# Moving VectorE's row work, shifting projections by one batch and alternating single steps in a fused attention kernel

**Trace summary.** One profiled execution on the slowest core, in us unless ns is written; L12 is line 12 of the kernel. 1 busy time (PEld: TensorE's weight loads), 2 busy tenths in 40 slices (PEclk: granted clock), 3 DMA queues, 4 the chain that ended last, 5 costly groups with the idle time before them and its releaser, 6 DMA issues.

```text
span 2411.7 us, 34838 instructions
## 1 busy us (share of the span) xinstructions
PE 2338.3 (97%) x13933; PEld 1484.1 (62%) x13933; DVE 1809.0 (75%) x1466; ACT 1346.0 (56%) x1459; POOL 640.1 (27%) x381
## 2 busy tenths in 40 slices
PE   8999998899999999999999999999999998999998
PEld 6887776345555555555555555555555556888887
DVE  6455447798889888889899988988888885444444
ACT  3433334777777777777777777777777772000000
POOL 1000002011323222232222222322223222666663
PEclk9999999999999999999999999999999999999999
DMA  7777875211311222121211122122212222222221
GB/s 279 258 266 258 285 261 198 41 36 47 78 45 45 64 55 60 45 67 45 67 45 45 54 69 56 45 54 58 67 45 58 61 71 107 87 87 89 93 87 61
DMA packets 160249, 231.60 MB, mean 96 GB/s; under 512 B 9614, under 2 KB 109934, under 8 KB 158318
## 3 DMA queue, kind: packets, MB, share of 16 engines
q1 hardware_dynamic: 136494, 178.27, 25.5%
q10 hardware_dynamic: 23616, 51.39, 5.7%
HBM read 140.50 MB, written 89.13 MB: 95 GB/s over the span
## 4 chain that ended last, share of the span: by engine, by line
PE 71%; DVE 5%; ACT 3%; issue 2%; POOL 1%; DMA 0%; ACTq 0%; DVEq 0%; POOLq 0%
PE bank L1372 20%; PE bank L1384 18%; PE bank L1447 14%; PE bank L1357 13%; ACT prob L821 3%; DVE acc L1118 2%; PE bank L1394 2%; POOL prob L663 1%; PE bank L1437 1%; PE bank L1402 1%; DVE acc L1114 1%; DVE r_den L1073 1%; DVE r_parts L1077 0%; DVE res L1090 0%; DMA wf<-wf_sim_d 0%
## 5 line engine op out<-in xcount | busy, mean ns | idle before, releaser
L821 ACT ACTIVATE prob<-bank 128x1024 f32<-128x1024 f32 x1088 | 1055.8, 1023 | 410.2 <-PE bank L1372 390.2
L1118 DVE TENSOR_TENSOR acc<-acc,prob 128x2048 f32<-128x2048 f32 x420 | 961.1, 2288 | 58.1 <-ACT prob L821 35.1
L1372 PE MATMUL bank<-q_st,keys 98*128 98x512 f32 x2176 | 646.8, 416 | 16.6 <-ACT prob L821 13.2
L1372 PEld LDWEIGHTS bank<-q_st,keys 98*128 98x128 f32 x2176 | 376.2, 189 | 352.7 <-ACT prob L821 259.7
L1384 PE MATMUL bank<-prob,v_t 128*32 128x512 f32 x4352 | 525.8, 601 | 0.0
L663 POOL TENSOR_SCALAR_AFFINE_SELECT prob<-prob 128x1024 f32<-128x1024 f32 x128 | 206.4, 1636 | 743.2 <-ACT prob L821 743.2
L1384 PEld LDWEIGHTS bank<-prob,v_t 128*32 128x32 f32 x4352 | 114.0, 109 | 263.4 <-issue 251.6
L1114 DVE TENSOR_TENSOR acc<-prob 128x2048 f32<-128x2048 f32 x60 | 137.6, 2293 | 118.4 <-ACT prob L821 87.9
L634 POOL TENSOR_SCALAR moments<-moments 128x1 f32<-128x1 f32 x64 | 66.8, 1044 | 596.7 <-DVE moments L878 568.9
L1357 PE MATMUL bank<-wo_hi,att_hi 128*128 128x512 f32 x512 | 209.0, 408 | 14.4 <-issue 11.3
L852 ACT ACTIVATE xs_hi<-bank 128x1024 fp32r<-128x1024 f32 x32 | 32.9, 1029 | 336.3 <-DVE y L883 328.3
(11 more groups left out here) (131 smaller groups left out, 2435.6 us busy)
## 6 DMA issues: line engine op xcount, KB each, us to landing
q_st<-q_hi_d SPq DMA_DIRECT2D x128, 256.0 KB
q_hi_d<-part_hi ACTq DMA_DIRECT2D x64, 256.0 KB, 2.2
q_lo_d<-part_lo ACTq DMA_DIRECT2D x64, 256.0 KB, 2.8
x_row<-x SPq DMA_DIRECT2D x32, 512.0 KB, 3.9
xb_d<-x_row SPq DMA_DIRECT2D x32, 512.0 KB, 3.9
q_st<-q_lo_d SPq DMA_DIRECT2D x64, 256.0 KB
res<-xb_d SPq DMA_DIRECT2D x32, 512.0 KB, 5.5
x_d<-res SPq DMA_DIRECT2D x32, 512.0 KB, 2.7
```

Of the source, the lines that this page charges most:

```text
L821: nc.scalar.activation(prob[:, s % SLOTS, 2 * p:2 * p + 2], bank[:, 2 * p:2 * p + 2], ACT.Exp, scale=SCALE).then_inc(p_done, 1)
L1118: nc.vector.tensor_tensor(acc[:, n % 2], acc[:, n % 2], new, ALU.add).then_inc(acc_done, 1)
L1372: last = nc.tensor.matmul(bank[:, g].rearrange("p (a n) -> p a n", n=P), keys[:, k // QT, k % QT * P:(k % QT + 1) * P], queries[:, :, g], ...
```

**Timings so far.**

| | before |
|---|---|
| median of 3 runs | 2414.62 us (2413.23 to 2415.41) |
| profiled execution, its own time | 2413.82 us |
| its span | 2411.7 us |
| TensorE busy | 2338.3 us (97%) |
| VectorE busy | 1809.0 us (75%) |
| ScalarE busy | 1346.0 us (56%) |
| GpSimd busy | 640.1 us (27%) |

**Computes.**

```python
q = (x @ wq_w.T + wq_b).reshape(b, t, 32, 32)
k = (x @ wk_w.T + wk_b); v = (x @ wv_w.T + wv_b)          # one head each
scores = jnp.einsum('bqhd,bkd->bhqk', q, k) / jnp.sqrt(32.0)
weights = softmax(where(causal, scores, -inf))
attn = jnp.einsum('bhqk,bkd->bqhd', weights, v).reshape(b, t, 1024)
x = layernorm(x + attn @ wo_w.T + wo_b)
x = layernorm(x + fp8_scaled_clip_matmul(x, ffn_weight))   # scales from max|x|, max|w|
```

**Change tried.** Residual sums are placed ahead of their step's add on VectorE rather than behind it. Except for the last two pairs' tiles, the statistics of a tile move from the step of its second sum to the next step that opens a group, and the deviation, scaling and maximum follow them. The output projection's parts and their sums are named two steps, that is one batch, later (less at the end of the last but one pair). In batches without a projection part, and only there, TensorE weighs the values of one step between the two scores rather than both after them.

```diff
--- before.py
+++ after.py
@@ -311,29 +311,36 @@
         LAST_GROUP = len(groups) - 1
         WF_ORDER = (6, 7, 4, 5, 0, 1, 2, 3)
 
+        SPLIT, HALF0, HALF0_END, SUM0, HALF1, HALF1_END, SUM1, DEVIATION, SCALE_ROW, LARGEST, STATISTICS = range(11)
+
         def places(q):
 
 
 
             p, second = divmod(q, 2)
             if p < len(pairs) - 2:
-                names = (13, 22, 28, 28, 30, 38, 38, 39, 44, 45) if second else (4, 6, 12, 12, 14, 20, 20, 22, 27, 28)
+                names = (13, 24, 30, 30, 32, 40, 40, 41, 46, 47) if second else (4, 8, 14, 14, 16, 22, 22, 23, 28, 29)
                 base = (p + 1) * PAIR
             elif p == len(pairs) - 2:
-                names = (11, 18, 22, 22, 24, 30, 30, 31, END, END) if second else (4, 6, 10, 10, 12, 16, 16, 18, 22, 23)
+                names = (11, 20, 24, 24, 26, 30, 30, 31, END, END) if second else (4, 8, 12, 12, 14, 18, 18, 19, 23, 24)
                 base = (p + 1) * PAIR
             else:
                 names = (END,) * 10 if second else (31,) + (END,) * 9
                 base = p * PAIR
-            return [base + at for at in names]
+            at = [base + at for at in names]
+            statistics = at[SUM1]
+            if p < len(pairs) - 2:
+                statistics = min(first for first in begins if first >= at[SUM1])
+                at[DEVIATION], at[SCALE_ROW] = statistics + 1, statistics + 6
+                at[LARGEST] = min([first for first in begins if 0 <= first - statistics - 7 <= 4] + [statistics + 7])
+            return at + [statistics]
 
         def at_place(name):
 
             return {places(q)[name]: q for q in range(TILES) if places(q)[name] < STEPS}
 
-        SPLIT, HALF0, HALF0_END, SUM0, HALF1, HALF1_END, SUM1, DEVIATION, SCALE_ROW, LARGEST = range(10)
         split_at, sum0_at, sum1_at, deviation_at = at_place(SPLIT), at_place(SUM0), at_place(SUM1), at_place(DEVIATION)
-        scale_at, largest_at = at_place(SCALE_ROW), at_place(LARGEST)
+        scale_at, largest_at, statistics_at = at_place(SCALE_ROW), at_place(LARGEST), at_place(STATISTICS)
         fillers = {}
         for q in range(LAST_A):
             at = places(q)
@@ -1100,6 +1107,10 @@
                 nc.vector.tensor_tensor(att_lo[q % 2][:], att[:, q % TILES_KEPT], att_hi[q % 2][:].bitcast(F32), ALU.subtract).then_inc(att_cut, 1)
 
             for s in range(STEPS):
+                if s in sum0_at:
+                    add_residual(sum0_at[s], 0)
+                if s in sum1_at:
+                    add_residual(sum1_at[s], 1)
                 if s < STEPS:
                     n, t = steps[s]
                     new = prob[:, s % SLOTS]
@@ -1116,18 +1127,14 @@
                         dve.wait_ge(p_done, 2 * s + 4)
                         dve.wait_ge(acc_done, s + SLOTS)
                         nc.vector.tensor_tensor(acc[:, n % 2], acc[:, n % 2], new, ALU.add).then_inc(acc_done, 1)
-                if s in sum0_at:
-                    add_residual(sum0_at[s], 0)
-                if s in sum1_at:
-                    add_residual(sum1_at[s], 1)
                 if s % 2 == 0 and s // 2 in group_of_den:
                     invert(group_of_den[s // 2])
                 if s % 2 == 0 and s // 2 - 1 in group_of_den:
                     normalise_group(group_of_den[s // 2 - 1])
                 if s in split_at:
                     lower_attended(split_at[s])
-                if s in sum1_at:
-                    q = sum1_at[s]
+                if s in statistics_at:
+                    q = statistics_at[s]
                     dve.wait_ge(y_read, 2 * q + 2)
                     moments_of(res[:, q % 2], stats[:, q % 2], moments[:, q % 2], ln1, q * LN)
                 if s in largest_at:
@@ -1414,9 +1421,13 @@
             for u in range(BATCHES):
                 scores(2 * u)
                 between(u)
+                single = u >= 1 and u not in fillers
+                if single:
+                    weigh_values(2 * u - 2)
                 scores(2 * u + 1)
+                if u >= 1 and not single:
+                    weigh_values(2 * u - 2)
                 if u >= 1:
-                    weigh_values(2 * u - 2)
                     weigh_values(2 * u - 1)
             weigh_values(STEPS - 2)
             weigh_values(STEPS - 1)
```

**Predicted.** The prediction took attention to be bound by TensorE once projections run between its steps, and VectorE's adds to limit the start. Its terms, 4 + 3 - 1 = 6 us faster, gave 2408.6 us, range 2398 to 2417.

**Outcome.** Run time stayed within half a per cent, down by 0.15%.

| | before | after |
|---|---|---|
| median of 20 runs each, measured together | 2414.23 us (2412.15 to 2418.29) | 2410.80 us (2408.50 to 2413.11) |
| ratio after to before, 95% interval | | 0.9985 (0.9978 to 0.9992) |
| profiled execution's span | 2411.7 us | 2410.0 us |
| TensorE / VectorE / ScalarE busy | 2338.3 / 1809.0 / 1346.0 us | 2344.6 / 1812.4 / 1346.3 us |
| GpSimd busy | 640.1 us | 535.9 us |

A forecast was written before the change was run, and what follows sets the result against it.

The forecast's parts named there:

- 4 us won beside the projections: Attention with output projections between its steps: the 3.1 us wait goes and perhaps 2 us of the rest, counted as 4 us.
- 3 us won at the start: First 80 us of attention, without projections: single-step alternation wins 3 of the 9.9 us that TensorE is idle.
- 1 us lost to the later projections: Start of attention: one batch more without projection work fills itself later with heavier batches, charged 1 us.
- a gain of over 0.2%: Whole kernel: faster by over 0.2%, given 0.53, against 0.32 for within 0.2% and 0.15 for slower.
- a wait of 3.1 us that goes: TensorE's wait before a projection matmul for VectorE's residual sum, over 1,330 us from 620 us on: expected to go.
- 2 us of the rest: TensorE's other gaps in the stretch with projections, from 620 us on: perhaps 2 us expected to go.
- The forecast's limit for this stage, VectorE: Start of attention, without projections: the pace can come nearer to VectorE's 2.29 us an add.
- The forecast's fear that more changes between score and value matmuls would cost TensorE time: Start of attention: alternation doubles these changes; part of a slower case of about 2420 us, slower given 0.15.
- The 10.8 us, which the forecast called without a releaser: TensorE's largest wait before a projection matmul, over 1,330 us from 620 us on: 10.8 us.
- VectorE's time being off the path but for one wait: Stretch with projections: beyond the 3.1 us wait for the residual sum, VectorE's freed time was taken as off the path.
- its way to the other side: Later projections lose 5 us more of TensorE's time than they return, VectorE held at sums: about 2420 us; slower 0.15.

**Why the prediction was right on the time, and wrong on where it comes from.**

The prediction forecast 2408.6 us from 2414.62, as 4 us won beside the projections, 3 us won at the start and 1 us lost to the later projections. The kernel took 2410.8 us (ratio 0.9985, interval 0.9978 to 0.9992), inside the range of 2398 to 2417 us, with 3.4 us won rather than 6; the outcome given the most weight, a gain of over 0.2%, is not what the median shows (0.15%). That the sum came this near is luck: two of its terms were wrong in opposite directions. The term of 4 us was also added up loosely, as its own parts, a wait of 3.1 us that goes and 2 us of the rest, make 5.1.

**The main cause of the gain is the alternation, one value product put between a batch's two scores, in about the first twenty batches of attention.** Put into the kernel before by itself it took 2409.35 us beside 2414.81 (ratio 0.9975, 0.9964 to 0.9985), and the rest of the change without it took 2417.77 us (1.0013, 1.0004 to 1.0022). Before, TensorE made both value products (1.85 us) after a batch's second scores, and ScalarE, which needs 3.87 us for a batch, sat idle 1.49 us in each; with one value product ahead of the second scores it waits 0.44 and 0.18 us, and a batch falls from 5.36 to 4.50 us. That is 2.25 us a step, less than the 2.40 us at which VectorE's adds follow each other without a wait, so VectorE falls behind, and at the ends of groups TensorE waits for it (1.81 us until 470.60 and 1.76 us until 507.53 in the kernel after). The forecast's limit for this stage, VectorE, was right. Mis-sized was the gain: 3 us of the 9.9 that TensorE was idle. The measured worth is 5.5 us alone and 7.0 us beside the other parts. From 440 to 520 us, where the forecast counted those 9.9 us, TensorE's idle time fell to 4.4 us, so 5.5 came back rather than 3; and the two batches between 431 and 440 us, ahead of the stretch that it counted, gain about 0.86 us each too. With the alternation alone the projections gave nothing of it back: the lead in the trace, that is how much earlier than in the kernel before a group's reciprocal starts, is 2.1 us at the fourth of the 64 groups and 2.0 at the last. The forecast's fear that more changes between score and value matmuls would cost TensorE time did not come true. The 1 us charged for moving the projections one batch later was far too small for what that move costs beside the alternation, 11.4 us, as told below.

**The 4 us beside the projections did not come: that step failed.** The rest of the change costs 3.0 us by itself, and in the traces the stretch with projections, from the fifth group's end to the last one's, grew from 1431.4 to 1434.6 us. The two waits that the forecast read did go: 10.8 us and 3.1 us between 620 and 1950 us are not in the profile after. The 10.8 us, which the forecast called without a releaser, were waits for VectorE's split of the attended values: each of the 14 ended 0.10 us after it, and one batch's distance took them away. But new waits came in their place: 9.1 us for the inverted denominators (3.1 before) and 3.2 us for a group's last add (none before).

**That step rested on VectorE's time being off the path but for one wait; it is on the path.** TensorE's denominators follow a group's last add, and their spreading follows VectorE's reciprocal, so a VectorE that is busy 88% of this stretch sets the end wherever its row work stands close to a group's end. Added to the alternation, the sums ahead of the add cost 12.1 us (2421.41 us): VectorE waited 38.4 us, 35 times, for a projection not yet done, and TensorE 15.9 us in all for the denominators (4.0 with the alternation alone, over the same 560 to 1990 us). The shift of the projections by one batch cost 11.4 us (2420.77 us): there TensorE waited 12.6 us for the denominators, 6.9 for residual sums (3.2 with the alternation alone) and 3.7 for exponentials (0.9). The forecast had named a VectorE held at an unfinished projection as its way to the other side, and it is real: it was outweighed, not absent.

**What pays for this is the move of the statistics to the steps that open a group.** With everything but that move the kernel took 2425.09 us (1.0046, 1.0032 to 1.0059), with it 2410.8. The forecast valued it at part of 4 us; it saves about 14 us. TensorE's waits for a group's last add, between 620 and 1950 us, fell from 15.0 to 3.2 us, and between 500 and 2010 us there are two stretches of 3.4 us at half clock (1.2 of 2.4 GHz) rather than four, 1.7 us each. The move takes 1.5 us of VectorE's work per tile from fixed places, some of them before a group's end, and puts it where VectorE waits for exponentials or a mask and has no add. The row maximum, 1.2 us of VectorE, is moved by the same edit, so how much each of them saves is not shown. Together they repair what the sums and the shift cost; what the move does without them wasn't tried.

**One loss was in nobody's sum.** The move puts a tile's deviation on GpSimd between two masks. Its first add there starts 7.8 us late, VectorE's opening add waits 7.2 us for the mask behind it, TensorE idles 1.1 and 2.4 us and then runs 3.4 us at half clock, and the lead over the kernel before falls from 6.4 us at the seventh group to 2.9 at the eighth. In the kernel before, an instruction of the trace changed GpSimd's configuration at 578.2 us (MODIFY_POOL_CONFIG) and that add began at 584.96, with no mask behind it before 604.92, and nobody waited. With one such add and power ahead of attention the kernel took 2408.16 us, 2.6 us less, and the lead at the eighth group was 7.8 us. The Trainium skill, "GPSIMD Engine Reference", section "Instruction dispatch", says that the first call to a freshly loaded function pays about 6 us with no instruction in the profile. The trace agrees in kind and shows somewhat more: from the change of configuration to the add, 6.7 us in the kernel before (578.2 to 584.96), 7.8 in the kernel after (601.1 to 608.89) and 6.9 in the one that pays it early (407.4 to 414.33).

**What stays open.** The waits don't add up to the time to the last microsecond. From the alternation alone to the alternation with the shift, TensorE's listed waits grow from 18.9 to 23.2 us, while the stretch from the fifth group's end to the last one's grows by 11.2 us (1431.5 to 1442.7), 1.7 of which is a stretch at half clock; where the other 5 us go isn't shown. The sums and the shift were each added to the alternation, but neither was left out of the whole change. And with the alternation alone at 2409.35 us and the whole change with the early first use at 2408.16 us, it isn't shown that the other parts gain anything, even together: the intervals (0.9964 to 0.9985, 0.9962 to 0.9983) overlap almost wholly.

**What to carry to other kernels.**

In a stage where no engine is full, the order of one engine's program is worth a look before any work is moved: half a batch's value products put between two scores gave the whole gain here. An engine that is busy 88%, as VectorE was between 620 and 1950 us, can be on the path wherever another one waits for its last result of a group. Move its side work to the steps where it has nothing to do, and before putting a wait for an unfinished product ahead of the add that others need, ask how late that product is: here this cost 12 us. When a helper's small operation is moved onto a chain, look at what its first use costs, and pay that cost where nobody waits.

**What the runs showed of the hardware.**

- Several waits of TensorE of about 2 us were followed by 3.4 us at half clock (1.2 of 2.4 GHz), 1.7 us more each. In the kernel after, a wait of 2.39 us ended at 618.43 and one of 2.12 us at 1443.48; the granted clock is 0.62 in the window behind the first and 0.57 in that behind the second, and 1.00 after both (length, PE busy, granted clock, DMA share, GB/s):

```profile
618.50:623.00 4.50, 4.50 (x41) 0.62 0.31 120
623.00:640.00 17.00, 17.00 (x103) 1.00 0.09 31
...
1445.00:1449.00 4.00, 4.00 (x19) 0.57 0.01 4
1449.00:1460.00 11.00, 11.00 (x92) 1.00 0.12 48
```

  The kernel before has no wait over 1 us between 430 and 2010 us, and no such stretch between 500 and 2010 us; the one without the statistics' move has four. Not every such wait had one. In the kernel without the statistics' move two waits of 1.89 us ended at 1055.25 and 1849.57 us, and only the second was followed by a stretch at half clock. In the kernel with GpSimd's early first use the clock stayed after 2.13 us of waiting that ended at 1441.55, and it was at half for 6.8 us from 655.7, near 2.10 us of waiting that ended at 656.04. So a wait can cost nearly twice what it shows, or more, and not in each run alike.
- GpSimd's operations on 128x1 elements take the length of VectorE's adds when they meet them. Between 620 and 1950 us the first of a deviation took 1995 ns on average before, with VectorE adding beside it, and 724 ns after, where it mostly falls in the time in which VectorE has no add: 21 of the 28 took 0.23 us and seven 2.2 to 2.3, while before one took 0.23 and one 1.78 and all others 2.07. This is the line of each, before and then after:

```profile
L634 POOL TENSOR_SCALAR moments<-moments 128x1 f32<-128x1 f32 x28 | 55.9, 1995 | 394.5 <-DVE moments L878 394.4
```

```profile
L641 POOL TENSOR_SCALAR moments<-moments 128x1 f32<-128x1 f32 x28 | 20.3, 724 | 12.1 <-DVE moments L885 10.5
```

  The Trainium skill, "SBUF — State Buffer", section "Who interferes with whom", says that a VectorE instruction with two inputs in SBUF contends with a GpSimd instruction that reads SBUF, and that the order of issue decides which of them blocks. The trace agrees, with these 1995 and 724 ns where the shortest took 0.23 us.
